# Graph attention and neighbour mean on one core: large tiles moved to multiples of 2 KB of a partition

**Profiler page.** How to read it: one execution, slowest core, us unless ns; L and a number is a source line. 1 busy time by engine, 2 the same in 40 slices (tenths; PEclk the granted TensorE clock), 3 DMA queues, 4 the chain that set the end, 5 groups by cost and what they waited for, 6 DMA issues and landing times. The chain is left out here.

```text
span 3264.2 us, 90131 instructions
## 1 busy us (share of the span) xinstructions
PE 3085.2 (95%) x33536; PEld 1753.2 (54%) x33536; DVE 2935.1 (90%) x5181; ACT 1929.5 (59%) x3380; POOL 157.2 (5%) x301
## 2 busy tenths in 40 slices
PE   2799999999999999999999999999997998799999
PEld 1344455555555554555555545555554443688887
DVE  4799999999999998999999989999996665999996
ACT  2566666666666666666666666666664222555554
POOL 1122100000000000000000000000000000111110
PEclk9799999999999999999999999999998999899999
DMA  8999943334334333433433343333332342788885
GB/s 227 236 223 226 260 159 127 126 127 153 123 121 150 127 125 127 140 126 127 146 135 126 126 141 126 123 121 126 126 126 62 103 119 80 159 181 180 185 179 124
DMA packets 312482, 474.96 MB, mean 146 GB/s; under 512 B 184384, under 2 KB 225344, under 8 KB 282688
## 3 DMA queue, kind: packets, MB, share of 16 engines
q1 hardware_dynamic: 280000, 389.61, 37.7%
q0 software_dynamic: 31696, 81.81, 12.8%
q10 hardware_dynamic: 688, 2.10, 0.2%
HBM read 406.32 MB, written 67.11 MB: 145 GB/s over the span
## 5 line engine op out<-in xcount | busy, mean ns | idle before, releaser
L553 ACT ACTIVATE pr<-pr,nmax 128x1024 f32<-128x1024 f32 x1024 | 1168.6, 1142 | 642.0 <-DVE nmax L507 638.8
L673 DVE CUSTOM_DVE_ANT_0 pr<-ps,mask 128x1024 f32<-128x1024 f32 x1024 | 1213.1, 1222 | 73.4 <-PE ps L371 64.5
L371 PE MATMUL ps<-k_st,q_st 64*32 64x512 f32 x16384 | 1007.6, 600 | 43.4 <-issue 33.1
L504 DVE STREAM_TRANSPOSE pr<-pr 128x768 f32<-128x768 f32 x1024 | 982.4, 966 | 0.6 <-ACT pr L553 0.6
L429 PE MATMUL po<-pr,v_st 128*64 128x256 f32 x6144 | 741.4, 383 | 0.3 <-DVE rden L514 0.3
L429 PEld LDWEIGHTS po<-pr,v_st 128*64 128x64 f32 x6144 | 407.6, 137 | 209.7 <-issue 42.8
L396 PEld LDWEIGHTS pt<-ident,pr 128*128 128x128 f32 x2048 | 215.0, 141 | 432.2 <-ACT pr L553 425.4
L371 PEld LDWEIGHTS ps<-k_st,q_st 64*32 64x32 f32 x16384 | 269.0, 105 | 328.8 <-issue 291.0
L1085 PE MATMUL p_o<-y_hi,keep_t 128*128 128x512 f32 x1024 | 399.9, 390 | 33.8 <-ACT keep_t L1043 33.8
L1085 PE MATMUL p_o<-y_lo,keep_t 128*128 128x512 f32 x1024 | 399.5, 390 | 0.0
L396 PE MATMUL pt<-ident,pr 128*128 128x128 f32 x2048 | 336.6, 287 | 0.9 <-ACT pt_sb L560 0.7
(11 more groups left out here) (75 smaller groups left out, 1602.7 us busy)
## 6 DMA issues: line engine op xcount, KB each, us to landing
mask<-mask_scr SPq DMA_DIRECT2D x224, 1024.0 KB, 5.0
weights<-in_adj POOLq DMA_DIRECT2D x128, 256.0 KB, 7.5
mask_scr<-mask SPq DMA_DIRECT2D x64, 512.0 KB, 5.0
weights<-mask_scr POOLq DMA_DIRECT2D x128, 256.0 KB, 6.3
q_st<-q_scr SPq DMA_DIRECT2D x256, 64.0 KB, 4.4
xs<-in_x SPq DMA_DIRECT2D x4, 2048.0 KB, 28.0
q_scr<-qt SPq DMA_DIRECT2D x32, 256.0 KB, 7.2
att_scr<-att_sb SPq DMA_DIRECT2D x128, 64.0 KB, 4.6
```

The costliest lines, as they stand in the source:

```text
L371: last = pe.matmul(ps[QT * r:QT * r + QT, m, half, :], q_st[dims, a, QT * j:QT * j + QT], c.k_st[e][dims, r, :], start=True, stop=True)
L504: dve.transpose(columns, columns).then_inc(s_xt, 1)
L553: act.activation(pr[a][:, j, :], pr[a][:, j, :], ACT.Exp, bias=nmax[:, (k - 1) % 2, m:m + 1], accum_out=rsum[:, a, j:j + 1]).then_inc(s_ex ...
L673: return dve.tensor_tensor_reduce(out=out, in0=scores, in1=mask, scale=1.0, scalar=LOWEST, op0=ALU.add, op1=ALU.max, accum_out=top)
```

**Timings so far.**

- median of 3 runs: 3268.25 us
- profiled execution: 3265.85 us
- its span: 3264.2 us
- TensorE busy: 3085.2 us (95%)
- VectorE busy: 2935.1 us (90%)
- ScalarE busy: 1929.5 us (59%)
- mean granted clock of TensorE: 0.983
- DMA, mean rate: 146 GB/s
- attention, 900 to 1700 us: TensorE busy: 786.60 us
- attention, 900 to 1700 us: VectorE busy: 767.03 us
- aggregation, 3000 to 3050 us: granted clock: 1.00

**Computes.**

```python
# x: 4096 x 512 float32; adj: 4096 x 4096 int32, symmetric, sparse, ones on the diagonal
h = relu(layernorm(x))
q, k, v = h, x2, v            # 8 heads of 64 columns, q scaled by 64 ** -0.5
scores = where(adj > 0, q @ k.T, -9e15)
x = x + softmax(scores) @ v
h = relu(layernorm(x))
keep = (adj > 0) & (cumsum(adj > 0, axis=1) <= 64)
nb_mean = (keep @ h) / max(keep.sum(1), 1)
x = x + leaky_relu(h @ W_line.T + b_line) + where(cnt > 0, leaky_relu(nb_mean @ W_nb.T + b_nb), 0)
```

**Modification.**

`border`, 1920 bytes in each partition, is allocated ahead of the weights, and `border_2`, 768 bytes, behind `side`. Nothing reads or writes either. By the formula of `BORDER` the first tile began 128 bytes into the partition. Weights (16 KB), biases (4 KB), keys, values and masks (8 KB each) are whole multiples of 2 KB, and so are `y_hi` and `y_lo` behind the biases, so all of them move from 128 bytes past such a multiple onto one. `ident`, `fold` and `side` have 1280 bytes together; with `border_2` the next tile of each of the first two parts, `pr` in attention, also begins at a multiple of 2 KB. No instruction is added, removed or put in another order.

```diff
@@ -44,6 +44,7 @@
 BEHIND = 3
+BORDER = (2048 - 128) // 4
 NEG = -9000000000000000.0
@@ -75,6 +76,8 @@
     with ExitStack() as kernel_ctx:
 
+
+        kernel_ctx.enter_context(nc.sbuf_tensor("border", [P, BORDER], F32))
         weights = kernel_ctx.enter_context(nc.sbuf_tensor("weights", [P, 2, D // P, D], F32))
         biases = kernel_ctx.enter_context(nc.sbuf_tensor("biases", [P, 2, D], F32))
@@ -114,6 +117,7 @@
     c.side = sb("side", [P, RANGES * QT], F32)
+    sb("border_2", [P, 2 * 256 - 2 * P - DH], F32)
     c.s_ident = sem("s_ident")
     c.masks = MaskSteps(c, sem)
     return c
```

**Predicted.** Attention was taken as paced by VectorE and TensorE together, the closing aggregation by a bare chain of products. 3268 us less 2 for transfers gave about 3266; the prediction was 3265 us, range 3239 to 3272 us.

**Outcome.** The kernel needs nearly the same time, 0.29% more.

The changed kernel takes 3277.88 us (median of 8 runs, 3276.13 to 3281.18), the kernel before 3268.35 us (8 runs, 3265.82 to 3271.10). The ratio is 1.0029, with a 95% interval from 1.0021 to 1.0038: slower by 9.5 us.

The account below looks back on a forecast made before the run.

Parts of the forecast that it names:

- The time changes only if an engine or a DMA runs at another rate: Whole kernel: no instruction is added and only start addresses move, so time changes only through rates from the new addresses.
- "No change" for VectorE's masking and transposing: Attention: VectorE's 1222 ns masking and 768-column transpose of 966 ns were expected to stay as they are.
- 13.5 ns more than their 512 columns need: Aggregation at the end: products take 226.8 ns against 213.3; held not to be line crossings, which would return 28 us.
- The linear layer, by which this was argued: Its weight reads cross 2 KB lines too, yet products take 0.428 us each for 0.427 us of columns: nothing lost.
- That transfers may gain a few per cent, 1 to 3 us, mostly off the chain of waits: Waits of 28.2 us for x, 34.5 for masks, 14.0 for turned masks may shrink slightly from rounder addresses.
- The way to "slower" that was named: Tiles sharing an offset within 2 KB collide between engines; 1% on VectorE's 2100 us adds 21 us, 3289 us.
- slower by over 0.2%: Whole kernel: the outcome of a time more than 0.2% above the kernel before, chance 0.15.
- the tiles behind the small constants were said to move by 640 bytes more: Tiles behind `side`: start addresses said to move by 640 bytes beyond the 1920 bytes of the others.
- VectorE's masking and transposing were put at 2100 us: VectorE's total for both operations, on which 1% slower was to add 21 us.
- the sum gave 3266 us: Whole kernel: 3268 less 2, about 3266 us, while the stated prediction was 3265 us.

**Why the prediction was wrong.**

The main cause of the measured 9.5 us is a jam of DMA transfers at the start of the aggregation: with the tiles that the DMA transposes read and write on a multiple of 256 bytes, the load of one mask tile lands after 21.9 us instead of 9.0, while two of these transposes are in flight, and TensorE's products wait for it. Moving only these tiles (and a tile of edges between them that no DMA touches) gave 3279.30 us, the same as the whole change with 3277.88; moving everything else gave 3266.07 us against 3269.23 of the kernel before in the same series; and with the second transpose held until the load had landed, the new layout took 3272.13 us and the old one 3271.37.

- "The time changes only if an engine or a DMA runs at another rate": held as far as it goes, and it was the DMAs, but by their collision and not by the rate of one alone.
- "No change" for VectorE's masking and transposing: right, 1222 and 966 ns in both kernels. Its reason was loose, as the masking reads scores and a mask in one operation. Up to 2755 us the two profiles agree within 1 us on each engine's busy time.
- The aggregation's products, with 13.5 ns more than their 512 columns need, were held not to come from a 2 KB line: right. The 2032 products at the end of the chain of waits took 460.94 us before and 463.27 after, the difference being the lower clock at their start, and in a stretch at full clock both kernels do 443 in 100 us. Where the 13.5 ns come from stays open. The linear layer, by which this was argued, kept its 5.74 us for 13 products.
- That transfers may gain a few per cent, 1 to 3 us, mostly off the chain of waits: this step failed. The gain is there, and larger than thought: the median DMA transpose lands in 3.9 instead of 4.8 us. But it was summed as if each transfer ran alone, and the load on the chain was given no price of its own. The DMA share of 0.99 between 2785 and 2798 us, at the start of the aggregation, should have led to the question what a faster transfer collides with. The answer there is the load that ends the longest wait of the chain before its products; it took 12.9 us longer, and in that stretch the DMA share rose from 0.99 to 1.20 while the rate fell from 179 to 102 GB/s.
- The way to "slower" that was named, collisions between engines on VectorE's tiles at 3289 us, didn't occur. The slower case came from transfers, and it had not been priced, so the range ended at 3272 us. That is 0.1% above the kernel before, although slower by over 0.2% had been given a chance of 0.15: range and chances didn't fit each other.
- Slips: the tiles behind the small constants were said to move by 640 bytes more, where the second border is 768 bytes; VectorE's masking and transposing were put at 2100 us, where 1213.1 and 982.4 make 2196; and the sum gave 3266 us beside a forecast of 3265. Nothing hung on them.

What isn't shown is how the addresses lead to the jam. The issues stand almost alike in time in both kernels, with the second transpose 0.2 us nearer to the first in the new one; that the faster first transpose tips the transfers behind it into the jam is a guess. That transposes at the old addresses can take 13 us as well, in the old layout with the hold, says that the old layout isn't free of such jams. The times of all executions point the same way: all 21 executions of the three layouts with these tiles on a multiple of 256 bytes and the products at their full pace took 3276.1 to 3282.0 us; of 59 with these tiles 128 bytes past one (the kernel before, and everything else moved), 54 took 3263.5 to 3272.3 us, and five, all of the kernel before, 3278.0 to 3282.4. No trace was kept of those five, so that they jammed at the same place isn't shown; if they did, the addresses turned a loss that came now and then into one that came each time.

**What to carry to other kernels.**

Read the DMA share of the stretch in which a transfer becomes faster: where it is near 1 and a load on the chain is in flight beside it, take the load's landing as uncertain by its own length or more (9.0 us here, and 9.6 to 13.0 us more in the four profiles that jammed), and put that into the range. A small loss of time with equal busy times is best looked for in the chain of waits of both kernels; here one row of it, 9.01 against 21.91 us, held nearly all. And an experiment that shifts addresses should keep tiles that one instruction reads together at the same offset to each other: two runs here put TensorE's two operands 128 bytes apart, which alone cost some 11 us and hid the answer.

**What the runs showed of the hardware.**

- With the stationary operand `keep_t` and the moving operand y at the same offset within 2 KB a float32r product of 512 columns comes every 225.7 ns (443 in 100 us, with both 128 bytes past a multiple of 2 KB, both 256 bytes past one and both on one). With one of the two on a multiple and the other 128 bytes past one it comes every 231.5 ns (432 in 100 us), whichever of them lies on the multiple, at a granted clock of 1.00: 2.6%. Other distances weren't tried. That was not expected.
- A DMA transpose of 2048 columns of bf16 between tiles on a multiple of 256 bytes lands in 3.6 us at best, and 128 bytes past one in 4.2 to 4.3 us. Its 256-byte packets take 17.9 and 22.4 ns on average with hardly any other packet beside them (the first transpose of the aggregation).
- DMA transposes and an ordinary load in flight together can slow each other down strongly: 4096-byte packets of the load took 551 ns on average instead of 309. The Trainium skill, "DMA: Bandwidth & Descriptors", section "Rules for kernel authors", says beside a rule on corrupted results that a transpose next to ordinary DMAs "needs nothing". In what was computed these runs agree; in time that company cost 12.9 us here.
